# Two-layer cross-attention: by-query products dealt by columns, later turn of the maxima, stores on another queue

## The edit

The by-query units are dealt out after each by-key unit (one head of one key block) by columns, where before they were dealt per key block of four heads. The turn of a half stands after four units of the next half, where it stood after one. TensorE's by-key products run two key blocks ahead of `values`, where it was one, and `totals` comes after every second key block. ScalarE works in pairs of key blocks, copies the accumulators at the start of a pair, and issues the stores of outputs and sums on its own queue. SyncE writes the maxima of the odd half ahead of its wait for the quad before and of the quad's loads; V is loaded after the second quad's queries and keys at the start, and ahead of them later. GpSimd waits for `values` alone. VectorE runs through `order` without a grouping by key block, and scans a piece of the mask after the turn of an even half, where it did so at the end of a quad.

```diff
--- before.py
+++ after.py
@@ -458,7 +458,8 @@
 RING = 3
 SBANKS, TBANKS = 3, 3
 PROBS = 6
-SUM_LAG = 2
+TURN_AFTER = 4
+MARGIN = 8 * CH
 
 
 def attend(nc, tag, q, k, v, att, sums, mask=None, scan=None):
@@ -494,32 +495,32 @@
     order = []
     for half in range(HALVES):
         units = units_of(half)
-        if half:
-            order += [units[0], (half - 1, "turn")] + units[1:]
-        else:
-            order += units
+        order += (units[:TURN_AFTER] + [(half - 1, "turn")] + units[TURN_AFTER:]) if half else units
     order.append((HALVES - 1, "turn"))
     weight = [x[5] if x[1] != "turn" else 0 for x in order]
     turn_at = [order.index((half, "turn")) for half in range(HALVES)]
     unit_done = [max(i for i, x in enumerate(order) if x[0] == half and x[1] != "turn") + 1 for half in range(HALVES)]
 
-    first = turn_at[0] + 1
-    LEAD = sum(x[5] for x in units_of(1)) + 4 * CH
-    asked, at, cols, RAMP = [], first, 0, 3 * CH
-    done = sum(weight[:first])
-    for g in range(N):
-        n, p = divmod(g, NP)
-        cols += HQ * steps[p][3]
+    size = [sum(x[5] for x in units_of(hf)) for hf in range(NCH)]
+    LEAD = max(size) + MARGIN
+    first, done = 0, 0
+    while done < size[0] + MARGIN:
+        done += weight[first]
+        first += 1
+    after, at, cols = [], first, 0
+    for u in range(HQ * N):
+        cols += steps[u // HQ % NP][3]
+        ramp = size[0] + MARGIN + (LEAD - MARGIN) * cols / size[0]
         mine = []
-        goal = min(cols + LEAD, done + HQ * steps[p][3] + RAMP)
-        ahead = min(g + 3, N - 1)
-        must = turn_at[ahead // NP * NCH + steps[ahead % NP][0]]
-        while at < len(order) and (done < goal or at <= must):
+        while at < len(order) and done < min(cols + LEAD, ramp):
             mine.append(at)
             done += weight[at]
             at += 1
-        asked.append(mine)
-    assert at == len(order)
+        after.append(mine)
+    after[-1] += range(at, len(order))
+    for half in range(HALVES):
+        u = HQ * (half // NCH * NP + first_of_half[half % NCH])
+        assert turn_at[half] < first + sum(map(len, after[:u]))
 
     with ExitStack() as ctx:
         m = Places(nc, ctx, tag)
@@ -618,47 +619,28 @@
                 sp.dma_start(piece[:, :, :], scan[0][x * SCAN:(x + 1) * SCAN, :, :].rearrange("t p n -> p t n")
                              ).then_inc(scan_loaded, 16)
 
-            def store_att(half):
-                n, hf = divmod(half, NCH)
-                sp.wait_ge(acc_out, half + 1)
-                sp.dma_start(att[n * P:(n + 1) * P, hf * CH:(hf + 1) * CH], att_sb[:, half % 2, :]
-                             ).then_inc(att_stored[half % 2], 16)
-
-            def store_sums(half):
-                n, hf = divmod(half, NCH)
-                sp.wait_ge(total_out, half + 1)
-                sp.dma_start(sums[n * HQ:(n + 1) * HQ, hf * CH:(hf + 1) * CH], sum_sb[0:P:DH, half % 2, :]
-                             ).then_inc(sum_stored[half % 2], 16)
-
             load_qk(0)
-            load_v(0)
             if not causal:
                 sp.dma_start(found[:, :], mask[1].rearrange("p a -> a p")).then_inc(found_loaded, 16)
                 load_mask(0)
             load_qk(1)
+            load_v(0)
             put_maxima(0)
             for n in range(NQ):
+                put_maxima(2 * n + 1)
                 if n:
                     sp.wait_ge(used, n * NP)
+                if n + 1 < NQ:
+                    load_v(n + 1)
                 if n + 2 < NQ:
                     load_qk(n + 2)
-                if n + 1 < NQ:
-                    load_v(n + 1)
                 if scan is not None and n < SCANS:
                     load_scan(n)
                 if not causal and n % QUADS == 0 and n // QUADS + 1 < B:
                     sp.wait_ge(mask_ready, (n // QUADS + 1) * KB)
                     load_mask(n // QUADS + 1)
-                if n:
-                    store_att(2 * n - 1)
-                    store_sums(2 * n - 1)
-                put_maxima(2 * n + 1)
-                store_att(2 * n)
-                store_sums(2 * n)
                 if n + 1 < NQ:
                     put_maxima(2 * n + 2)
-            store_att(HALVES - 1)
-            store_sums(HALVES - 1)
             if scan is not None:
                 sp.wait_ge(scanned, SCANS + 1)
                 sp.dma_start(scan[1], most_masked[:, SCANS:SCANS + 1]).then_inc(scan_stored, 16)
@@ -696,8 +678,7 @@
             for pair in range(N // 2):
                 g = 2 * pair
                 w, w2 = steps[g % NP][3], steps[(g + 1) % NP][3]
-                pool.wait_ge(used, g + 1)
-                pool.wait_ge(exps, HQ * (g + 2))
+                pool.wait_ge(used, g + 2)
                 to = probs[:, g % PROBS, :, w - w2:w]
                 nc.gpsimd.tensor_tensor(to, to, probs[:, (g + 1) % PROBS, :, 0:w2], ALU.add).then_inc(added, 1)
                 b, x = divmod(pair, QUADS * NP // 2)
@@ -718,21 +699,42 @@
                     act.wait_ge(sum_stored[half % 2], half // 2 * 16)
                 nc.scalar.activation(sum_sb[:, half % 2, :], total[:, :], ACT.Copy).then_inc(total_out, 1)
 
-            for g in range(N):
-                w = steps[g % NP][3]
-                if g >= PROBS:
-                    act.wait_ge(summed, (g - PROBS) // 2 + 1)
-                for h in range(HQ):
-                    u = HQ * g + h
-                    act.wait_ge(t_ready, u + 1)
-                    nc.scalar.activation(probs[:, g % PROBS, h, 0:w], t_bank[:, u % TBANKS, 0:w], ACT.Exp, scale=SCALE
-                                         ).then_inc(exps, 1)
-                if g and ends_half(g - 1):
-                    copy_acc(half_of(g - 1))
-                if g > SUM_LAG and ends_half(g - SUM_LAG - 1):
-                    copy_total(half_of(g - SUM_LAG - 1))
+            def store_att(half):
+                n, hf = divmod(half, NCH)
+                act.wait_ge(acc_out, half + 1)
+                act.dma_start(att[n * P:(n + 1) * P, hf * CH:(hf + 1) * CH], att_sb[:, half % 2, :]
+                              ).then_inc(att_stored[half % 2], 16)
+
+            def store_sums(half):
+                n, hf = divmod(half, NCH)
+                act.wait_ge(total_out, half + 1)
+                act.dma_start(sums[n * HQ:(n + 1) * HQ, hf * CH:(hf + 1) * CH], sum_sb[0:P:DH, half % 2, :]
+                              ).then_inc(sum_stored[half % 2], 16)
+
+            for pair in range(N // 2):
+                acc_of = half_of(2 * pair - 3) if pair > 1 and ends_half(2 * pair - 3) else None
+                total_of = half_of(2 * pair - 5) if pair > 2 and ends_half(2 * pair - 5) else None
+                if acc_of is not None:
+                    copy_acc(acc_of)
+                if total_of is not None:
+                    copy_total(total_of)
+                if pair >= PROBS // 2:
+                    act.wait_ge(summed, pair - PROBS // 2 + 1)
+                for g in (2 * pair, 2 * pair + 1):
+                    w = steps[g % NP][3]
+                    for h in range(HQ):
+                        u = HQ * g + h
+                        act.wait_ge(t_ready, u + 1)
+                        nc.scalar.activation(probs[:, g % PROBS, h, 0:w], t_bank[:, u % TBANKS, 0:w], ACT.Exp,
+                                             scale=SCALE).then_inc(exps, 1)
+                if acc_of is not None:
+                    store_att(acc_of)
+                if total_of is not None:
+                    store_sums(total_of)
             copy_acc(HALVES - 1)
+            store_att(HALVES - 1)
             copy_total(HALVES - 1)
+            store_sums(HALVES - 1)
 
         @block.vector
         def _(dve):
@@ -769,13 +771,11 @@
                 nc.vector.tensor_reduce(most[:, :], found[:, :], AX.X, ALU.max).then_inc(flag_ready, 1)
                 dve.wait_ge(flag_ready, 1)
                 nc.vector.tensor_copy(flag[:, :], most[:, :]).then_inc(flag_ready, 1)
-            for i in range(first):
+            for i in range(len(order)):
                 maxima(i)
-            for g in range(N):
-                for i in asked[g]:
-                    maxima(i)
-                if scan is not None and g % NP == NP - 1 and g // NP < SCANS:
-                    scan_masks(g // NP)
+                half = order[i][0]
+                if scan is not None and order[i][1] == "turn" and half % NCH == 0 and 0 < half // NCH <= SCANS:
+                    scan_masks(half // NCH - 1)
             if scan is not None:
                 dve.wait_ge(scanned, SCANS)
                 nc.vector.tensor_reduce(most_masked[:, SCANS:SCANS + 1], most_masked[:, 0:SCANS], AX.X, ALU.max
@@ -855,22 +855,24 @@
                                             start=j == 0, stop=True, skip_group_check=True)
                 last.then_inc(summed, 1)
 
+            def scores(u, masked):
+                by_key(u // HQ, u % HQ, masked)
+                for i in after[u]:
```

(23 more changed lines are left out.)

## The program it belongs to

```python
# layer 0
Q, K, V = q @ Wq.T + bq, k @ Wk.T + bk, k @ Wv.T + bv        # split into 16 heads
scores = jnp.where(causal, einsum('bhqd,bhkd->bhqk', Q, K) / 32 ** 0.5, -1e9)
att = einsum('bhqk,bhkd->bhqd', softmax(scores), V)
att_h = layer_norm(att + q, ln_g, ln_b)
x = gelu(att_h @ W1.T + b1) @ W2.T + b2 + att_h
# layer 1
q, k, v = x @ q_w + q_b, ctx @ k_w, ctx @ v_w + v_b          # rotary on q and k
attn = softmax(where(mask, -inf, einsum('bhnc,bhmc->bhnm', q, k) * 32 ** -0.5))
out = einsum('bhnm,bhmd->bhnd', attn, v) @ proj_w + proj_b + x
```

## The kernel as it stood

| what | value |
|---|---|
| median of 3 runs | 3694.42 us (3692.45 to 3697.51) |
| profiled execution, its own time | 3695.22 us |
| its span | 3693.6 us |
| TensorE products busy | 3142.3 us (85%) |
| VectorE busy | 1934.0 us (52%) |
| GpSimd busy | 1481.5 us (40%) |
| ScalarE busy | 1346.6 us (36%) |
| DMA | 362.24 MB, mean 98 GB/s |

### Profiler output for the unedited kernel

The page is one execution under the profiler, slowest core; times in us unless marked ns, Lnnn a source line. Parts: engine busy times, 40 slices in busy tenths (PEclk is TensorE's granted clock), DMA queues, the critical chain, the costliest instruction groups (busy, mean ns, idle before and its releaser), DMA issues. The chain is left out here.

```text
span 3693.6 us, 44704 instructions
## 1 busy us (share of the span) xinstructions
PE 3142.3 (85%) x16224; PEld 1978.2 (54%) x16224; DVE 1934.0 (52%) x3013; ACT 1346.6 (36%) x2357; POOL 1481.5 (40%) x576
## 2 busy tenths in 40 slices
PE   5999968788878891899999996639999999999957
PEld 4888844344444441788888785524444444444426
DVE  6556545455445444444444444746666666666623
ACT  1222204444444451222222222214555555555521
POOL 3322313333333342122222124446657657655555
PEclk9999968888898885999999998868999999999979
DMA  6556572442442303211111113562324232232049
GB/s 211 183 199 213 174 187 55 104 92 64 98 90 54 88 19 117 63 46 46 43 44 46 46 46 109 181 177 67 77 50 101 50 80 70 61 75 49 16 146 287
DMA packets 237156, 362.24 MB, mean 98 GB/s; under 512 B 19761, under 2 KB 127794, under 8 KB 236978
## 3 DMA queue, kind: packets, MB, share of 16 engines
q1 hardware_dynamic: 217074, 291.07, 29.0%
q0 software_dynamic: 19904, 68.73, 6.1%
HBM read 240.71 MB, written 118.49 MB: 97 GB/s over the span
## 5 line engine op out<-in xcount | busy, mean ns | idle before, releaser
L702 POOL TENSOR_TENSOR att_probs<-att_probs 128x2048 f32<-128x2048 f32 (+1 forms) x224 | 883.0, 3942 | 961.8 <-PE att_acc L842 959.9
L728 ACT ACTIVATE att_probs<-att_t_bank 128x512 f32<-128x512 f32 (+3 forms) x1792 | 890.0, 555 | 896.1 <-PE att_t_bank L824 633.4
L757 DVE TENSOR_REDUCE att_row_max<-att_s_bank 128x1 f32<-128x512 f32 (+3 forms) x1024 | 643.7, 636 | 520.4 <-PE att_s_bank L808 255.8
L824 PE MATMUL att_t_bank<-att_qs,att_ks 97*128 97x512 f32 (+3 forms) x1792 | 744.6, 438 | 122.8 <-DMA att_qs<-att_neg_max 110.8
L808 PE MATMUL att_s_bank<-att_ks,att_qs 96*128 96x512 f32 (+3 forms) x1792 | 729.9, 427 | 90.0 <-issue 57.1
L824 PEld LDWEIGHTS att_t_bank<-att_qs,att_ks 97*128 97x128 f32 x1792 | 352.7, 202 | 569.5 <-issue 243.8
L757 DVE TENSOR_REDUCE att_unit_max<-att_s_bank 128x1 f32<-128x512 f32 (+3 forms) x768 | 472.6, 615 | 301.7 <-PE att_s_bank L808 182.9
L808 PEld LDWEIGHTS att_s_bank<-att_ks,att_qs 96*128 96x128 f32 x1792 | 360.2, 202 | 192.3 <-issue 78.6
L842 PE MATMUL att_acc<-att_probs,att_vs 128*32 128x512 f32 (+3 forms) x3584 | 460.4, 588 | 0.0
L1184 DVE CAST ffn_g_hi<-ffn_gelu 128x512 fp32r<-128x512 f32 x128 | 85.1, 665 | 356.3 <-ACT ffn_gelu L1097 355.9
L854 PE MATMUL att_total<-att_probs,att_ones 128*32 128x512 f32 (+1 forms) x1792 | 249.2, 631 | 3.2 <-POOL att_probs L702 3.2
(11 more groups left out here) (143 smaller groups left out, 4101.3 us busy)
## 6 DMA issues: line engine op xcount, KB each, us to landing
scratch_v<-proj_full SPq DMA_DIRECT2D x64, 256.0 KB
att_qs<-scratch_q0h SPq DMA_DIRECT2D x64, 256.0 KB, 6.3
att_ks<-scratch_k0h SPq DMA_DIRECT2D x32, 512.0 KB, 10.8
att_vs<-scratch_v SPq DMA_DIRECT2D x32, 512.0 KB, 14.2
scratch_att<-att_att_sb SPq DMA_DIRECT2D x64, 256.0 KB, 2.0
att_qs<-scratch_q1h SPq DMA_DIRECT2D x64, 256.0 KB, 6.3
att_ks<-scratch_k1h SPq DMA_DIRECT2D x32, 512.0 KB, 11.0
q_raw<-scratch_x POOLq DMA_DIRECT2D x10, 1024.0 KB, 9.5
```

Source lines behind the costliest of these rows:

```text
L702: nc.gpsimd.tensor_tensor(to, to, probs[:, (g + 1) % PROBS, :, 0:w2], ALU.add).then_inc(added, 1)
L728: nc.scalar.activation(probs[:, g % PROBS, h, 0:w], t_bank[:, u % TBANKS, 0:w], ACT.Exp, scale=SCALE).then_inc(exps, 1)
L757: nc.vector.tensor_reduce(to[:, half % 2, h * HT + t:h * HT + t + 1], s_bank[:, i % SBANKS, 0:w], AX.X, ALU.max).then_inc(s_free, 1)
L824: last = nc.tensor.matmul(to[:, 0:w], ks[0:ROWS + 1, n % RING, h, j * P:(j + 1) * P], qs[0:ROWS + 1, n % RING, hf, h, q0 - hf * CH:q0 - hf ...
```

## A guess before measuring

The prediction took TensorE, busiest in both attention stages, as the bound, so the end moves by what it stops waiting for: 3694 - 111 - 50 - 35 + 40 + 5 = 3543, rounded to 3545 us, from 3490 to 3610 us.

## Measured

The kernel needs nearly the same time, 0.49% more.

The changed kernel takes 3710.84 us (median of 15 runs, 3699.06 to 3719.47) against 3693.28 us for the kernel before on the same chips (3681.41 to 3701.42): a ratio of 1.0049, 95% interval 1.0037 to 1.0061. It is half a per cent slower, where about 148 us less had been forecast.

A forecast was written before the change was run, and what follows sets the result against it.

The forecast's parts named there:

- Stops for the row of maxima, 111 us less: Almost all in the causal attention: TensorE's 16 stops for the maxima SyncE writes into the queries should go, 111 us less.
- The stops ahead of the turn: Both attention stages: with the turn after four units instead of one, about 50 of TensorE's 55.6 us of waits go.
- The 5 us set aside: Second (masked) attention: the four-unit gap before a write of maxima is short, so 5 us come back.
- The mask scan, 40 us more: Scan moved to after a turn: VectorE stands 8 us, TensorE about 5 us, in eight quads, 40 us more.
- 35 us from the clock in the causal attention: Causal products: fewer stops help the clock, which ran at 0.89 there, so 35 us less.
- The masked attention, some 29 of the 50 us of stops less and 5 more: Masked attention: some 29 of the 50 us of waits before the turn go; 5 us return for a short gap.
- The way to the other side that I named: Late scan loads hold VectorE some 25 us longer in eight quads, clock falls: about 3750 us; chance of slower 0.05.

## Afterwards

### Why the prediction was wrong

The prediction took stops of TensorE out of the two attention stages (111 us for the row of maxima that SyncE writes into the queries, 50 us ahead of the turn that transposes these maxima), took another 35 us off for the clock, and gave 45 us back for the mask scan and a close turn: 3545 us. What it had wrong is the masked attention. It kept every operation at its length of before there, and did not follow the moved write into that stage.

The main cause of the slowdown: in the masked attention TensorE's by-query products give VectorE the row maxima of each half (512 queries of four heads; two halves make a quad) in two pieces, and the new order puts VectorE's combine of these two, 128x16 elements, at the very start of an addition of GpSimd in 31 of 32 halves, and while that addition runs the combine does not get on. It takes 4.53 us where it took 0.17 before the change, TensorE stands about 2.6 us behind it and then runs at the lower clock for a while (granted clock 0.50 from 2912.4 to 2915.6 us, behind one of these stops). With the lead by which the by-query products of that stage run ahead of the by-key products (those that ScalarE takes the exponentials from) larger by two units of 512 columns, and nothing else changed, every combine takes 0.17 us again, a half takes 28.4 us instead of 34.1, and the kernel takes 3538 us instead of 3711. The second cause is the mask of the next batch, which is loaded some 28 us later because the write of the odd half's maxima stands ahead of it: with that load alone moved ahead of the write the kernel takes 3647 us. With both it takes 3474 us, 6% less than before the change.

The Trainium skill has a rule on this. "SBUF — State Buffer", section "SBUF: two separate sides", says that VectorE and GpSimd share a pair of ports that one operation holds whole and until its end, and that a VectorE operation with two SBUF inputs takes part when GpSimd reads SBUF. The traces agree for the additions: the combine reads two SBUF tiles and ends 0.04 us behind GpSimd's addition, wherever in the addition it begins (in the causal attention 15 of 16 combines begin 2.15 us into an addition before the change and 2.92 us after it, last 1.33 and 0.58 us, and end 0.03 us behind it), while VectorE's maxima over a score bank take 0.68 us whether or not that addition runs.

Point by point:

- *Stops for the row of maxima, 111 us less.* Right: 110.8 us became 2.6. The stops ahead of the turn, 55.6 us, of which 50 were to go: right, 4.5 are left. The 5 us set aside for a turn too close to its write in the masked attention were not needed.
- *The mask scan, 40 us more.* Right in its mechanism, too small: VectorE stands 70.2 us in eight stops for the mask piece (8.8 each, 8 forecast), TensorE 63.2 us (7.9 each, 5 forecast). The three score banks covered some 0.9 us of each stop, where I took 3.
- *35 us from the clock in the causal attention.* Half right: with the scans over, the clock is 1.00 (0.89 before); while they last it is 0.86. The whole causal stage is 97.9 us shorter, where the terms that act there (111 us, some 21 of the 50, the 35, less the 40) made some 127.
- *The masked attention, some 29 of the 50 us of stops less and 5 more.* (32.1 of the 55.6 us ahead of the turn lay there.) Here the sum fails, in both directions: it makes the stage 24 us shorter, and the stage became 114.7 us longer. First, it counted only TensorE's idle time. Before, the by-query products at the end of each half came in bursts that VectorE's 0.6 us per maximum set, and the profile draws those products as busy, so a share of 94% busy (188.87 of 200 us) hid it. The timeline of the kernel before, last burst of a half:

```profile
2885.19 0.40 PE L808 MATMUL att_s_bank<-att_ks,att_qs 96*128 96x512 f32 x1
2885.42 0.40 PE L824 MATMUL att_t_bank<-att_qs,att_ks 97*128 97x512 f32 x1
...
2888.49 1.58 PE L808 MATMUL att_s_bank<-att_ks,att_qs 96*128 96x512 f32 x3
...
2890.16 1.09 PE L808 MATMUL att_s_bank<-att_ks,att_qs 96*128 96x512 f32 x2
...
2893.45 0.27 PE L799 MATMUL att_s_bank<-att_ident,att_row_max 128*16 128x128 f32 x1 [0.99 <-DVE att_row_max L762]
```

  Three products take 1.58 us there, where two follow each other in 0.23 us a little earlier. A half took 32.3 us on average; dealt by columns, and without the collision, it takes 28.4. Over 31 halves that is 121 us, four times what I had counted. How the 3.9 us of a half divide among the bursts, the stop of 1.0 us ahead of the turn and the clock (0.97 before, 1.00 with both edits) no run separates. Second, the sum took every operation at its length of before. It did not ask which operations of GpSimd would run while VectorE's combine did, after the order had changed for all three engines: 5.7 us per half, 177 us over 31 halves. Third, it read the move of the maxima's write ahead of the loads only in the causal stage, where that turn comes early; in the masked stage it comes at the middle of the quad and holds every load behind it, the mask's too: TensorE waits 56.9 us for GpSimd's sums, and moving that load gave 64 us back. Together, 177 and some 60 us more and 121 less make 116, close to the 114.7 measured.
- *The way to the other side that I named* was the scans. They cost more than forecast, but cannot make the kernel slower: the causal stage with them is still 98 us shorter.

So the gain that was forecast is there, and more than that: with both costs taken away the kernel takes 3474 us. It was taken back by a collision between two engines that a regular schedule repeats in every half, and by one load behind a wait.

### What to carry to other kernels

When a change makes a schedule regular, it can also fix the phase between engines: here the combine collided in 31 of 32 halves, and with two units more lead in none. Look for operations whose length changed with the same shape and count (here 0.17 to 4.53 us, which shows as VectorE's busy time, while no wait names GpSimd), and try a shift of a unit or two before judging the schedule. When an engine's queue holds waits, follow each move of one in every stage that uses the code: ask for every entry behind it when it will now start.

### What the runs showed of the hardware

- A VectorE operation of 128x16 elements with two SBUF inputs grows from 0.17 to 4.53 us when it starts 0.05 us behind an addition of GpSimd of 128x2048 elements (4.55 us). Ahead of the addition by 0.05 us, with eight units more lead, it took 0.18 us. In the causal attention, with other phases, its median is 0.58 us after and 1.33 us before the change; it ends 0.03 us behind the addition both times.
- The same shows outside the attention: after the change, eight subtractions of VectorE in the projections (L406, two SBUF inputs) took 4.94 to 4.98 us instead of 0.69, each having begun some 0.36 us behind a subtraction of GpSimd.
- Not so beside GpSimd's expansion of the mask, which has one input (128x1024 uint8 to bf16, 2.77 us): with eight units more lead nine combines ran for 0.17 us inside the last 0.41 us of the expansion's span, one of them from 2768.06 us on (expansion 2765.70 to 2768.47). In the kernel before, one ran in the middle of such a span:

```profile
2795.41 2.77 POOL L689 TENSOR_SCALAR att_addend<-att_bits 128x1024 bf16<-128x1024 uint8 x1 [6.40 <-DMA att_bits<-in_mask]
...
2796.92 0.17 DVE L762 TENSOR_TENSOR att_row_max<-att_row_max,att_unit_max 128x16 f32<-128x16 f32 x1
```

  The rule of the Trainium skill named above would have the combine wait there, as the expansion reads SBUF; in these places the traces do not show it. Spans of GpSimd in the profile are rough, and why the expansion does not hold the combine stays open.
